# Early source tiles of the second sum between the rounds of the first, on one TensorE

### Which function is being tuned?

```python
    def _L1_gnn_ref(x, edge_index, w0a, b0a, w0b, b0b, w1a, b1a, w1b, b1b, w2a, b2a, w2b, b2b):
        ...
        for wa, ba, wb, bb in layers:
            agg = jax.ops.segment_sum(x[src], dst, num_segments=n)
            h = x + agg
            h = jnp.maximum(h @ wa + ba, 0.0) @ wb + bb
            x = jnp.maximum(h, 0.0)
        return x
    ...
    x = _layernorm(x + _L0_gnn_ref(x, edge_index, ...), axis=-1)
    x = _layernorm(x + _L1_gnn_ref(x, edge_index, ...), axis=-1)
    x = _layernorm(x + _L2_gnn_ref(x, edge_index, ...), axis=-1)
    x = _layernorm(x + _L3_gnn_ref(x, edge_index, edge_weight, ...), axis=-1)
```

### Which lines change?

After rounds 2, 3, 4 and 5 of sum one (counted from 0), TensorE runs a group of steps of sum two: the first 12, 14, 22 and 18 source tiles of its rounds 1 to 4. The first two groups multiply plain fp32 rows by fp32 strips (one part, four matmuls in a step), the other two use the fp32r parts (eight in a step). ScalarE copies each group's sums out of PSUM, they are stored in HBM, brought back as slabs, and added by matmuls with the identity in the later round, which then has the other source tiles only. VectorE no longer waits for the scatters while it counts, sums the first epoch of weights ahead of the sums and the second between groups three and four; the rows of sum one are normalized earlier among its counting units. Half of the wipe of plane 1 moves into the first layer. The last epoch of plane 1 is scattered behind the third layer's gathers, and only the fourth layer's rounds that need it wait for it. Sum one has 7 landing strips instead of 13. The gathers of run ends in the third layer have room of their own and no longer wait for room to come free.

```diff
-LANDING = 5
+LANDING, LANDING_NEAR = 7, 5
...
-RING = 13
-UNITS_AHEAD = 10
+EARLY = ((2, 1, 12), (3, 2, 14), (4, 3, 22), (5, 4, 18))
+PLAIN = 2
+HELD = {d: (e, n) for e, (_, d, n) in enumerate(EARLY)}
+EARLY_BANKS = (2, 3, 4, 6)
+BEHIND = 10
+BEFORE_ROWS = 3
...
-def wait_scattered(m, engine, u):
-    g, a, _ = UNITS[u - 1]
-    k = batches_of(0).index((g, a)) - UNITS_AHEAD
-    if k >= BATCHES_BEFORE:
-        done = m.s_cells[0][k % BUFS]
-        engine.wait_ge(done.sem, 16 * BATCH * (k // BUFS + 1))
...
         m = self.m
+        late = []
         if not self.after:
-            wait_cells(m, sp, self.n)
+            wait_cells(m, sp, self.n, BEFORE_LATE)
+            for r in range(len(ROUNDS) - 1):
+                t = sum(ROUNDS[:r + 1])
+                late.append(sp.value_load(m.need[P - 1:P, t - 1:t], min_val=m.s_late.at(0), max_val=m.s_late.at(1)))
+            late.append(m.s_late.at(1))
         for r in range(len(ROUNDS)):
             a, b = self.columns(r)
+            if late:
+                sp.wait_ge(m.s_late.sem, late[r])
             for s in range(TILES):
                 n = r * TILES + s
...
+
+    @property
+    def plain(self):
+        return self.early is not None and self.early < PLAIN
+
+    @property
+    def ends(self):
+        return self.j == self.size - 1
...
+    def begin_group(self, pe, step):
+
+        m, r = self.m, step.r
+        if step.early is not None:
+            pe.wait_ge(m.s_out.sem, self.after.at(m.s_out, quads_by(EARLY[step.early][0] - 1)))
+            if step.early:
+                pe.wait_ge(m.s_spilled.sem, m.s_spilled.at(4 * step.early))
+            return
+        if r == 0 and self.after:
             pe.wait_ge(m.s_drained.sem, self.at(m.s_drained, 0))
-        if self.wide:
-            pe.wait_ge(m.s_low.sem, self.at(m.s_low, n + 1))
+            pe.wait_ge(m.s_spilled.sem, m.s_spilled.at(4 * len(EARLY)))
+        apart = 1 if self.wide or self.alone is not None else 2
...
+    def step(self, pe, step):
+        m, nc = self.m, self.m.nc
+        r, s = step.r, step.s
+        self.wait_laid(pe, step)
+        if step.own is not None:
+            pe.wait_ge(m.s_own.sem, m.s_own.at(step.own + 1))
+        if step.j == 0:
+            self.begin_group(pe, step)
...
+            self.wait_made(pe, step)
         elif r == 0 and self.after and s in first_tiles():
-            pe.wait_ge(m.s_out.sem, self.after.at(m.s_out, quad_of(s) + 1))
-        strip, fixed = self.strip(n), (0 if r else P)
+            self.wait_made(pe, step)
+        strip, fixed = self.strip(step), (0 if r else P)
         parts = m.row_parts if self.alone is not None else (m.high, m.low_part)
         for k in range(self.blocks):
-            for part in range(len(parts)):
...
+            for part in range(1 if step.plain else len(parts)):
+                if step.plain:
+                    rows = self.source(s)[:, k * P:(k + 1) * P]
+                elif self.wide:
+                    rows = self.ring(step)[:, part, k * P:(k + 1) * P]
                 else:
                     rows = parts[part][:, s, :]
-                begin = s == 0 and part == 0
+                begin = step.j == 0 and part == 0
+                ends = step.early is not None and step.ends and part == (0 if step.plain else len(parts) - 1)
+                own = self.is_own(r * TILES + s) and step.own is None
+                if own and step.plain:
+                    i, c = divmod(s - sum(ROUNDS[:r]), QUAD)
+                    nc.tensor.matmul(m.psum[:, self.bank_of(step, k, i), c * P:(c + 1) * P], rows, m.identity[:, :], start=False, stop=False)
                 for _, i, tiles in quads_of(r):
                     nodes = len(tiles) * P
                     a = fixed + i * QUAD * P
-                    mm = nc.tensor.matmul(m.psum[:, self.bank(r, k, i), 0:nodes], rows, strip[:, a:a + nodes], start=begin, stop=False)
...
+    def add_held(self, pe, r):
+
+        m = self.m
+        e, _ = HELD[r]
+        pe.wait_ge(m.s_slab.sem, m.s_slab.at(16 * 2 * len(EARLY)))
+        for k in range(self.blocks):
+            for _, i, tiles in quads_of(r):
+                nodes = len(tiles) * P
+                m.nc.tensor.matmul(m.psum[:, self.bank(r, k, i), 0:nodes], m.identity[:, :], m.slab(e)[:, k, i * QUAD * P:i * QUAD * P + nodes],
+                                   start=False, stop=False)
+
+    def spill(self, act, step):
+
+        m = self.m
+        self.wait_used(act, step.p)
+        if step.early:
+            act.wait_ge(m.s_spill_stored.sem, m.s_spill_stored.at(16 * 2 * step.early))
+        for k in range(self.blocks):
+            for _, i, tiles in quads_of(step.r):
+                nodes = len(tiles) * P
+                m.s_spilled.up(m.nc.scalar.copy(m.bounce(k)[:, i * QUAD * P:i * QUAD * P + nodes],
+                                                m.psum[:, self.bank_of(step, k, i), 0:nodes]))
+
+    def store_spilled(self, sp, e):
+
+        m = self.m
+        sp.wait_ge(m.s_spilled.sem, m.s_spilled.at(4 * (e + 1)))
+        for k in range(2):
+            m.s_spill_stored.up(sp.dma_start(m.held[e, :, k, :], m.bounce(k)), 16)
+
+    def bring_slabs(self, sp, step):
+
+        m = self.m
+        self.wait_used(sp, step.p - step.j - 1)
+        sp.wait_ge(m.s_last.sem, counted_by(EPOCHS - 1))
+        sp.wait_ge(m.s_spill_stored.sem, m.s_spill_stored.at(16 * 2 * len(EARLY)))
+        for e in range(len(EARLY)):
+            for k in range(2):
+                m.s_slab.up(sp.dma_start(m.slab(e)[:, k, :], m.held[e, :, k, :]), 16)
+
+
...
+    def make_high(self, act, step, before):
+
+        m = self.m
+        if step.parted == 0:
+            act.wait_ge(m.s_wiped[1].sem, 16 * TILES)
+        if step.early is not None or step.r == 0:
+            self.wait_made(act, step)
+        if before is not None:
+            self.wait_used(act, before)
+        m.s_high.up(m.nc.scalar.activation(self.ring(step)[:, 0, :], self.source(step.s), ACT.Relu))
+
+    def make_low(self, dve, step):
+
+        m = self.m
+        dve.wait_ge(m.s_high.sem, m.s_high.at(step.parted + 1))
+        high = self.ring(step)[:, 0, :].bitcast(fp32)
+        m.s_low.up(m.nc.vector.scalar_tensor_tensor(self.ring(step)[:, 1, :], self.source(step.s), 0.0, high, ALU.max, ALU.subtract))
...
+def count_steps(layers):
+
+    first, second, third = layers
+    groups = []
+    for r in range(len(ROUNDS)):
+        groups.append((first, r, range(TILES), None))
+        groups += [(second, d, range(n), e) for e, (after, d, n) in enumerate(EARLY) if after == r]
+    groups += [(second, r, range(HELD[r][1] if r in HELD else 0, TILES), None) for r in range(len(ROUNDS))]
+    groups += [(third, r, range(TILES), None) for r in range(len(ROUNDS))]
+    steps, casts, laid, parted, own = [], [], {True: 0, False: 0}, 0, 0
...
+        for j, s in enumerate(tiles):
+            step = Step(sums, take, r, s, early, len(steps), j, len(tiles))
+            steps.append(step)
+            if sums.alone is not None:
+                continue
+            step.cast, by = len(casts), sums.by_vector(r, s)
+            if step.cast >= STRIPS:
+                step.replaced = casts[-STRIPS].p
+            casts.append(step)
+            laid[by] += 1
+            step.laid = laid[by]
+            if sums.wide and not step.plain:
+                step.parted = parted
+                parted += 1
+            if sums.is_own(r * TILES + s) and not step.plain:
+                step.own = own
+                own += 1
+    return steps
+
+
+def net_beside(steps, p):
+
+    step = steps[p]
+    if step.early is not None:
+        return None
+    sums, r = step.sums, step.r
+    before, old = (sums, r - 1) if r else (sums.after, len(ROUNDS) - 1)
+    if before is None:
+        return None
+    parts = len(quads_of(old)) * before.parts
+    gap = min(5, step.size // parts)
+    at, beyond = divmod(step.j, gap)
+    return (before, old, at) if beyond == gap - 1 and at < parts else None
+
+
+def weighed_by(steps, p):
+
+    last_early = max(step.p for step in steps if step.early == PLAIN)
+    rest = [step for step in steps if step.sums.alone is None and step.early is None]
+    if p <= last_early:
+        return EACH
+    if p < rest[0].p:
         return 2 * EACH
-    passed, all_units = 2 * min(p + 1 - STEPS, STEPS) + max(0, p + 1 - 2 * STEPS), 3 * STEPS
-    return min(WIDE, 2 * EACH + (WIDE - 2 * EACH) * passed * 100 // (SHARE * all_units))
-
...
         def _(pool):
             scatter_cells(m, pool, 0, BATCHES_BEFORE, len(batches_of(0)))
-            scatter_cells(m, pool, 1, 0, len(batches_of(1)))
+            scatter_cells(m, pool, 1, 0, BEFORE_LATE)
...
-                if r == 1 and s == 0 and sums.alone is None:
+            weighed = 0
+            for p, step in enumerate(steps):
+                sums, r, j = step.sums, step.r, step.j
+                if r == 1 and j == 0 and sums.alone is None and step.early is None:
```

(132 more changed lines are left out.)

301 lines of the change are left out of this document (160 added, 141 removed).

### What does the profiler show before the change?

How to read it: one execution, slowest core, us unless ns; L and a number is a source line. 1 busy time by engine, 2 the same in 40 slices (tenths; PEclk the granted TensorE clock), 3 DMA queues, 4 the chain that set the end, 5 groups by cost and what they waited for, 6 DMA issues and landing times. The chain is left out here.

```text
span 7085.2 us, 45427 instructions
## 1 busy us (share of the span) xinstructions
PE 3683.4 (52%) x13778; PEld 2243.4 (32%) x13778; DVE 2981.5 (42%) x6586; ACT 1731.0 (24%) x2167; POOL 3403.1 (48%) x3349
## 2 busy tenths in 40 slices
PE   3000000130043455999999881000105999999999
PEld 2000000010011112577777770000103555555554
DVE  3766566546655660035555634545457100000111
ACT  2333333011100000146666662222224000000000
POOL 4777775657666675036665627777773000000000
PEclk6555555565565656999999995555557999999999
DMA  3565554599211112544445763333335888888888
GB/s 105 201 216 188 191 198 152 170 382 369 93 55 30 54 45 74 151 121 109 108 111 148 214 196 107 103 107 98 107 98 179 269 294 292 292 297 293 294 303 272
DMA packets 551335, 1255.80 MB, mean 177 GB/s; under 512 B 119278, under 2 KB 281684, under 8 KB 542388
## 3 DMA queue, kind: packets, MB, share of 16 engines
q1 hardware_dynamic: 430116, 1126.46, 46.8%
q0 software_dynamic: 119952, 125.65, 7.6%
q10 hardware_dynamic: 1024, 0.79, 0.0%
HBM read 873.83 MB, written 378.71 MB: 177 GB/s over the span
## 5 line engine op out<-in xcount | busy, mean ns | idle before, releaser
L839 POOL DMA_INDIRECT plane<-total,cell x1568 | 1617.3, 1031 | 1147.2 <-DVE passing L816 524.6
L471 POOL DMA_INDIRECT gb<-rows,src x1564 | 1584.6, 1013 | 592.0 <-issue 545.3
L1016 PE MATMUL psum<-gb,big 128*128 128x512 f32 (+1 forms) x4116 | 1588.4, 541 | 3.6 <-DVE gb L1040 1.8
L1016 PEld LDWEIGHTS psum<-gb,big 128*128 128x128 f32 x4116 | 769.8, 191 | 720.5 <-issue 504.6
L1415 PE MATMUL psum<-gb,row_part 128*128 128x512 f16 (+1 forms) x2058 | 527.6, 389 | 767.0 <-issue 382.7
L1415 PE MATMUL psum<-strips,ring 128*128 128x512 f32 (+1 forms) x2744 | 623.3, 381 | 48.1 <-DVE ring L1450 23.9
L2489 ACT COPY gb<-turned 128x1632 f32<-128x1632 f32 (+3 forms) x138 | 450.9, 3267 | 727.5 <-DVE turned L2584 387.3
L1435 ACT CAST strips<-gb 128x896 fp32r<-128x896 f16 (+1 forms) x617 | 572.9, 947 | 161.5 <-DMA gb<-plane 48.7
L2510 PE MATMUL psum<-identity,end_top 128*8 128x128 f32 (+1 forms) x2 | 0.8, 376 | 1173.4 <-DVE end_top L2590 1173.4
L1415 PEld LDWEIGHTS psum<-strips,ring 128*128 128x128 f32 x2744 | 491.3, 191 | 127.7 <-issue 67.0
L1415 PEld LDWEIGHTS psum<-gb,row_part 128*128 128x128 bf16 x2058 | 196.7, 101 | 1034.2 <-issue 911.0
(11 more groups left out here) (420 smaller groups left out, 4610.5 us busy)
## 6 DMA issues: line engine op xcount, KB each, us to landing
gb<-plane SPq DMA_DIRECT2D x882, 448.0 KB
gb<-plane SPq DMA_DIRECT2D x882, 224.0 KB
plane<-turned SPq DMA_DIRECT2D x49, 3200.0 KB
plane<-turned SPq DMA_DIRECT2D x49, 1600.0 KB
gb<-plane SPq DMA_DIRECT2D x147, 512.0 KB
runs<-gb SPq DMA_DIRECT2D x33, 1748.0 KB
runs<-gb SPq DMA_DIRECT2D x33, 1610.0 KB
gb<-plane SPq DMA_DIRECT2D x147, 256.0 KB
```

Source lines behind the costliest of these rows:

```text
L471: m.s_rows[b % BUFS].up(nc.gpsimd.indirect_dma_start(m.batch(b, columns, row)[:, j, 0:width], None, table, bass.IndirectOffsetOnAxis(ap=m. ...
L839: done.up(m.nc.gpsimd.indirect_dma_start(plane, bass.IndirectOffsetOnAxis(ap=m.cell[:, r:r + 1], axis=0), total[:, r:r + 1], None), 16)
L1016: mm = nc.tensor.matmul(m.psum[:, self.bank(r, 0, i), 0:nodes], rows, slot[:, a:a + nodes], start=(s == 0), stop=False)
```

### What were the times without the change?

| what | us |
|---|---|
| median of 3 runs | 7115.05 (7094.3 to 7134.47) |
| the profiled execution, its own time | 7086.96 |
| span of its profile | 7085.2 |
| TensorE busy (matmuls) | 3683.4 (52%) |
| VectorE busy | 2981.5 (42%) |
| GpSimd busy | 3403.1 (48%) |
| the scatters of GpSimd, 1568 of them | 1617.3 |
| sum one's first matmul starts at | 1904.69 |

### Faster or slower?

The kernel now needs 2.0% more time.

The changed kernel takes 7246.87 us (median of 10 runs, 7224.03 to 7280.62) against 7098.25 us for the kernel before, run beside it (7074.89 to 7134.47): a ratio of 1.0199, with a 95% interval of 1.0174 to 1.0224. It is slower by about 2%.

What follows compares the result with a forecast made beforehand. The prediction took TensorE to bound sum two and its slow issue to hold sum one. It summed 85 - 153 - 40 + 15 + 20 = -73, rounded to -75 us, giving 7040 us, range 6940 to 7150.

Steps and rivals of the forecast that it cites:

- small costs: Across the kernel: spills, slabs and group changes about 15 us, the first-layer wipe share and late scatters about 20 us.
- about 20: First layer and late scatters: the moved wipe's share and the late scatters together cost about 20 us.
- 66 steps of sum two: Sum two, bounded by TensorE: 66 steps fewer at 2.33 us each save 153 us.
- What the groups cost where they stand: Sum one: the four early groups' 424 matmuls are largely paid at about 5 per us, some 85 us.
- the groups do not fill idle time: Sum one is not short of work, so the four groups must largely be paid for, some 85 us.
- The earlier start: Sum one starts some 190 us earlier, doing 190 products less at the end, a gain near 40 us.
- The feared other side: Sum one: scatters restart before group four, 424 matmuls cost over 250 us, time about 7210 us; chance of slower 0.15.

### Why was the prediction wrong?

The prediction was 75 us less than before, from early groups that shorten sum two, an earlier start of sum one, and small costs. The kernel is slower by 2.0%, about 149 us, and the direction was missed.

**The main cause.** The change puts the last 91 scatters of the second plane behind the third layer's gathers, where they run as one unbroken stream beside the first round of the fourth layer, and such a stream slows TensorE, VectorE, ScalarE and the loads of strips. From the first plane product of the fourth layer to the last it took 1680.8 us before and 1812.3 after the change, 131.5 of the 153.0 us that the span grew by. With the scatters put back alone that stretch was 1705.7 us; with nothing but the late scatters added to the kernel before it was 1786.8. So having them there costs 106 to 107 us in the stretch. With the scatters left where the change puts them, but each waiting for the one before to land, it was 1713.8: 98.5 us of the cost come from issuing them without a break. The whole kernel loses less by the move, since the same scatters cost something beside sum three as well: the kernel before with nothing but the late scatters added took 0.94% longer (0.69% to 1.2%), about 67 us. That makes them the largest single part of the loss that was isolated, a little under half of it.

The step of the prediction that failed here is the "about 20" for the late scatters and the moved wipe together. No row stood behind it, and it left out what the other engines lose beside the scatters.

**It was in the rows.** Sum one in the kernel before gets 203 products done in 200 us beside an unbroken stream of scatters and 253 in 50 us without it, with nothing to wait for but issue. The prediction read this rightly, used it to price the early groups, and named it as the danger in sum one. It did not ask where else the change would place such a stream. In the fourth layer TensorE has no time to give: in the kernel before it is busy for 97.26 of 100 us where the changed kernel scatters.

**A second stream, not priced at all.** The change also gives the gathers of run ends room of their own, so that GpSimd no longer waits between them. What reads as a wait saved became 49 indirect DMAs without a break ahead of the same rows: with that wait put back, on top of the paced scatters, the stretch fell by 37.2 us, to 1676.6. The whole kernel then took 0.27% less than the kernel before (0.04% to 0.5%), with the early groups still in it; whether the groups lose there too was not run.

**What 66 steps of sum two are worth: 153 us forecast, 94 measured.** The prediction took 2.33 us for a step, 100 us over 43 steps. The four rounds that lost steps took 438.0 us before and 343.9 after, 1.43 us for a step. A likely reason, which no run tests, is that the average holds the small networks and the ends of rounds, and these stay when a round has fewer steps. Two rounds of sum two that lost no step took 30 us longer (208.8 to 238.8). With the scatters put back and the groups taken away they took 229.4, so most of that does not come from the groups; what it comes from is open.

**What the groups cost where they stand: 85 us forecast, 163 measured.** The prediction counted 424 matmuls at about 5 per us. For the two groups in fp32r parts that was right: 320 matmuls took 36.9 and 30.3 us, 4.8 per us. The miss is in the two groups of plain fp32 rows, 104 matmuls in the prediction's count, some 21 us of the 85. They took 53.5 us for 12 steps and 42.7 for 14. In the trace these 104 are 208, two for each (count; minimum, median and maximum ns; first and last start):

```profile
L1447 PE MATMUL psum<-plain_strips,big x208: 486/592/1061, 2613.1 to 2780.6; 128*128 128x512 f32 x52, 128*128 128x384 f32 x52
```

The second of these groups ran in the pause of the scatters, at 1.3 of the counted matmuls per us instead of 5. The first, from 2612.67 to 2666.15, had the scatters beside it until about 2643, and TensorE did 39 matmuls from 2620 to 2640, against 90 from 2660 to 2680, when they had stopped. That the groups do not fill idle time was right: with the late scatters put back and the groups taken away the kernel was 55 us faster than with them (7124.65 against 7180.18; 43 us by the ratios to the kernel before), and sum three ended 86.6 us earlier in the trace. So the groups lose as well, and are the second part of the loss.

**The earlier start: 190 us and 40 us of gain forecast, 105 and 56 measured.** The wipe was gone by 1600 as forecast, yet the first product came at 1799.82, since the strips then waited for the scatters. Round 2 of sum one ended at 2612.67 instead of 2668.49. That the gain came out near the forecast is luck: just over half of the forecast lead brought more than the forecast gain. Nor is the size firm: with the late scatters put back, which is the same code up to there, round 2 ended at 2574.65.

**The feared other side** was that the second set of weights would start the scatters again inside sum one, before group four, and that the 424 matmuls would then cost "over 250 us". The scatters did start again, and stretched round 5 to 158.5 us; but the kernel before has the same, 167.1 us in its round 3, so this made no difference between them, and group four took 30.3 us behind them. The 250 us do not follow from the prediction's own rates either: at about one per us 424 matmuls are over 400 us, and with only the 144 of group four at that rate the sum is about 200.

Together, at the end of sum three, where the change was meant to act: sum one starts 104.9 us earlier and ends 97.1 later, sums two and three are 81.2 us shorter, and sum three ends 15.9 us later, which is within what kernels with the same code differ by there (30 us). The gain that was expected never came, the late scatters took 107 us in the fourth layer, and the run ends most of the 25 that were left there when the scatters were put back. What the spills, the slabs and the moved wipe cost by themselves no run shows.

The Trainium skill, "DMA: Bandwidth & Descriptors", section "Queues, rings and completion order", says that each of the 16 DMA engines takes its queues in turn, a packet at a time. No run here shows these turns. The trace does not show full DMA engines as the reason: they were 7% busy in the 100 us where TensorE did 46 matmuls instead of 351.

### What carries over to other kernels?

As this kernel shows, work on an engine that looks free need not be free: an unbroken stream of small indirect DMAs cost 106 us beside a stage that TensorE bounds. Price such a stream by what the other engines do beside one elsewhere in the same trace, and keep it away from stages that bound the end, or pace it by waiting for each to land. A wait that holds such a stream back can be worth more than the wait costs, here 37.2 us. And take the price of a step that is to be removed from the difference of two rounds, not from an average that may hold work which stays (2.33 us by the average here, 1.43 by the difference).

### What did the runs show of the hardware?

- An unbroken stream of indirect DMAs from GpSimd (78 of 128 cells each in 100 us) slows several engines at once, while the DMA engines are 7% busy: beside it TensorE did 46 matmuls instead of 351, VectorE 72 instructions instead of 195, ScalarE 21 instead of 92. With the stream held back until the first round of the fourth layer was done, the loads that SyncE issues were late too: TensorE waited 59.5 of 140 us for strips, and the DMA engines were 14% busy in a window of 50 us within them. TensorE's granted clock reads 0.57 and 0.58 in those windows, a mean of its two levels (1.2 and 2.4 GHz), while it does little.
- The rate of the stream matters, but the runs show no rate that costs nothing. With 13 in 50 us TensorE was busy for 48.12 of 50 us, and the stretch was 8.1 us longer than with no scatters in it. At some 30 in 50 us it is open: in sum three of the kernel before TensorE did 632 matmuls from 3900 to 4050 beside 88 scatters and 483 from 4100 to 4200 beside none, 4.2 against 4.8 per us (the weight sums of VectorE that feed the scatters stop there too, and the two are not told apart). In sum two of the same kernel, where those sums pace the scatters to 119 in 200 us, TensorE is busy for 189.83 of 200 us, with no stretch of the same work without scatters to set beside it; the scatters and TensorE there:

```profile
3300.00:3500.00 200.00, 130.28 (x119) 0.97 0.42 111
...
3300.00:3500.00 200.00, 189.83 (x868) 0.97 0.42 111
```

- What in the chip carries this is open. One idea is the engines' supply of instructions. The Trainium skill, "Runtime: NRT & Kernel Launch", section "Instruction fetch mechanics", says that each sequencer fetches its instructions through a DMA queue of its own, in blocks of 16 KiB. The changed kernel's page agrees on the size (1.82 MB in 111 packets are 16.4 KB each), but no run here shows that a fetch came late (queue, kind: packets, MB, share of 16 engines):

```profile
q8 instruction: 111, 1.82, 0.1%
```

- Taking the wipe away from 1600 to 1800 (DMA share 0.96 to 0.06) did not make the scatters faster: 141 in 200 us with it, 137 without.
